# A decoder's TensorE steps without the 180 identity products that stood ahead of 134 of them

## The chip, the cores and the metric

The kernel runs on one core of one Trainium2 chip. The metric is the device time of one execution in microseconds (us). Of the kernel before, three timed executions took 1594.58, 1597.3 and 1601.17 us, median 1597.3 us. A difference of 0.5% is 8 us.

## The reference

Two decoder layers with post-normalisation on x of 16 x 256 x 256 (batch, tokens, width), with a context ctx of the same shape. Every one of the six parts is added to the running x and normalised over the width:

```
x = layernorm(x + self-attention(x, 16 heads of 16, rotary q and k))
x = layernorm(x + gated linear attention(q = x, k = v = ctx, 8 heads of 32, decay matrix, group norm))
x = layernorm(x + ffn0(x)):  act_quant(x) @ ternary(w_gate).T and w_up;  h = relu(g)**2 * u;  act_quant(h) @ ternary(w_down).T
x = layernorm(x + self-attention(x, 16 heads of 16))
x = layernorm(x + cross-attention(x, ctx, 16 heads of 16, biases))
x = layernorm(x + relu(x @ W1 + b1) @ W2 + b2),  inner width 1024
```

## The kernel before, in words

A batch element is one unit of work of 256 tokens. Four lanes each take four of the sixteen elements, one after the other, and their steps are interleaved. `lane_steps` lists the steps of one element: transposes (`xT`, `ctx`), projections (`qk`, `v`), then for each attention eight `max` steps (scores of two heads into PSUM, L785, which VectorE reduces to row maxima, L1198), `negmax`, eight `exp` steps (the scores again, shifted by the maximum, L804, which ScalarE exponentiates, L1025), `pv` (weights times values, L822), `proj`, and `norm`. Between the first and the second attention stand the linear attention (`gates`, `vm`, `turn`, `decay`, `mix`, `mixv`, `mixnorm`) and the ternary feed-forward part (`quant`, `gate`, `up`, `hT`, `down`); the element ends with `up1` and `down1`.

Five programs run side by side, one for each engine, and meet only at semaphores. On each engine the order of the lanes' steps is written out by hand as a string of lane numbers (`TURNS`), and each engine takes its steps strictly in that order. The 8 banks of PSUM are given to TensorE's 1665 uses by a second string (`PLACES`). Before a use, `claim` waits on the semaphores that say that the earlier user of those banks has been read out (`freed_by`). Then the step waits for its operands, issues its products, and the last one raises `bank_full`, on which VectorE or ScalarE waits.

A third string, `FILL`, has one digit for each of the 1665 uses: 1531 are 0, 99 are 1, 24 are 2 and 11 are 3, in all 180 in 134 places. `claim` issues that many products after its wait and before the step's own waits:

```
for _ in range(fill_at[it, name, L, occ, unit, j]):
    pe.matmul(b[:, 0:2 * P], ident, cst[:, 0:2 * P], start=True, stop=True)
```

They multiply 256 columns of constants by the identity in float32 (the trace has two instructions for each, 360 in all, line L688) and write into the bank just claimed. The step's own first product starts a new sum there, so that nothing reads them. Of the 180, 53 stand ahead of `max` steps, 17 ahead of `exp`, 14 ahead of `hT`, 11 ahead of `decay`, the rest ahead of 19 other kinds.

Of the kernel before, what the change touches and what calls it, by code (L numbers as in the profile page):

```python
# [16 lines left out]
P = 128  # L17
# [127 lines left out]
def lane_program(lane):  # L145
# [90 lines left out]
    "61430472046420630462516302305731656204620720535407271607451573673"  # L236
)


FILL = (  # L240
    "2301000000000120300100022030032101001000200000000010000000000000000010000001003001000000000100100000"
    "0000000000001000211020000200001000000001000000000001000000000001000000001100100011000001000000000000"
    "0000000000010000000201000001000000000010000000000000002010000000000000000000000000000000000000000000"
    "0000000000000000100000000010000000000000000000000000000000000000000000000000000000000000000000000000"
    "0000000000000000000000000000000000000000000000000000000000000000000000000000000000000000000000000000"
    "0002010000000000000000000000010100101100100000000000000001000000000000000000000001000101001033020000"
    "0000000001010010000000000001000000100000000000000000000000000000000000000000000000010000011000000000"
    "0000000000000000000000000000000000000000000000001000000000000000000000000000000000000000000000000000"
    "0000000000000000000000000000000000000000000000000000000000000000000000000100000000000000000000000000"
    "0000000000000000000100200000000000000000000000001011122000000001000000000000000000000000000000000000"  # L250
    "1101020012100310000000000000000000000000000000000000000000000001000000101000001000000000000000000000"
    "0000000000000001000100000000000000011000000001000100000000000000000000000000000000000000000000000000"
    "0000001000000000000000000000000000000000000000000000000000000000000000000000000000000000000000000000"
    "0000000000000000000000000000000000001100000110000000000000000100000000000000000000010000100000000000"
    "0000000002002100000000000000010100100303002010000000100000000000000000000000000000000000000010000000"
    "0000000000000000000000000213000201010000000000000000000000000000100010000000000000000000000000000000"
    "00000000000000101020000000000100000000000000000000000000000000000"
)

def engine_program(engine):  # L260

    ways = [iter([s for s in lane_program(L) if engine in PARTS[s[1]].split()]) for L in range(LANES + 1)]
    out = [next(ways[int(c)]) for c in TURNS[engine]]
    assert all(next(way, None) is None for way in ways), engine
    return out


def uses_of(step):

    it, name, L, occ, unit = step  # L270
    if name in ("pv", "mixv"):
        return [((it, name, L, occ, unit, 0), 1)] if unit % 2 == 0 else []
    width = WIDTH.get(name, 0)
    return [((it, name, L, occ, unit, 0), width)] if width else []
# [51 lines left out]
def decoder_kernel(nc, x, ctx, consts, w_qkv0, w_proj0, w_gates, b_gates, w_gate, w_up, w_down,  # L326
# [3 lines left out]
    with es:  # L330
        def sb(name, shape, dt=F32):
            return es.enter_context(nc.sbuf_tensor(name, shape, dt))
# [22 lines left out]
        cst = sb("cst", [P, C_SEL])  # L355
        ident = cst[:, C_ID:C_ID + P]
# [193 lines left out]


        use_at, user, count, places = {}, [None] * BANKS, [0] * BANKS, "".join(PLACES)
        fill_at, fills = {}, "".join(FILL)
        for step in engine_program("pe"):
            for key, width in uses_of(step):
                first = int(places[len(use_at)])
                earlier = [user[b] for b in range(first, first + width)]
                count[first] += 1
                fill_at[key] = int(fills[len(use_at)])
                use_at[key] = (first, count[first], [w for k in dict.fromkeys(earlier) if k for w in freed_by(*k)])  # L560
                user[first:first + width] = [key] * width
        assert len(use_at) == len(places) and len(user) == BANKS

        def place(it, name, L, occ, unit, j=0):
            first = use_at[it, name, L, occ, unit, j][0]
            return psum[:, BANK * first:min(BANK * first + 2 * BANK, BANK * BANKS)]
# [114 lines left out]
        def _(pe):  # L681
            def claim(it, name, L, occ, unit, j=0):
                first, _, earlier = use_at[it, name, L, occ, unit, j]
                for done, count in earlier:
                    pe.wait_ge(done, count)
                b = place(it, name, L, occ, unit, j)
                for _ in range(fill_at[it, name, L, occ, unit, j]):
                    pe.matmul(b[:, 0:2 * P], ident, cst[:, 0:2 * P], start=True, stop=True)  # L688
                return b

            def filled(ins, it, name, L, occ, unit, j=0):
                ins.then_inc(bank_full[use_at[it, name, L, occ, unit, j][0]], 1)
# [25 lines left out]
            for step in engine_program("pe"):  # L718
                it, name, L, occ, unit = step
                if name == "sums":  # L720
                    b = claim(*step)
                    pe.wait_ge(set_pool, N_POOL)
                    pe.wait_ge(scaled_w, 3)
                    filled(pe.matmul(b[:, 0:3], ones_sq, w_scale[:, :, 0], start=True, stop=True), *step)
                elif name == "ctx":
                    b = claim(*step)
                    pe.wait_ge(c_loaded[L], it * 16 + 16)
                    filled(turn_x(C[L], b), *step)
                elif name == "xT":
                    b = claim(*step)  # L730

                    def wait_tile(t):
# [6 lines left out]
                elif name == "rope":  # L739
                    b = claim(*step)  # L740
# [3 lines left out]
                    for k in range(KT):  # L744
                        ins = pe.matmul(b[:, 0:512], XT_[L][:, k, unit * P:(unit + 1) * P], W_qkv[0][:, k, 0:2 * DIM],
                                        start=(k == 0), stop=(k == KT - 1))
                    filled(ins, *step)
                elif name == "qk":
                    b = claim(*step)
# [20 lines left out]
                elif name == "v":  # L770
                    b = claim(*step)
# [6 lines left out]
                elif name == "max":  # L778
                    b = claim(*step)
# [8 lines left out]
                elif name == "negmax":  # L788
                    b = claim(*step)[:, :].bitcast(F16)
# [7 lines left out]
                elif name == "exp":  # L797
                    b = claim(*step)
# [8 lines left out]
                elif name == "pv":  # L807
                    first = (it, name, L, occ, unit - unit % 2)
                    b = place(*first) if unit % 2 else claim(*first)
# [8 lines left out]
                    for t in range(TT):  # L818
                        for j in range(4):
# [3 lines left out]
                                            start=(t == 0), stop=(t == TT - 1))  # L823
# [4 lines left out]
                elif name == "mixnorm":  # L828
                    b = claim(*step)
# [6 lines left out]
                elif name == "proj":  # L836
                    b = claim(*step)
# [4 lines left out]
                elif name == "gates":  # L842
                    b = claim(*step)
# [7 lines left out]
                elif name == "vm":  # L851
                    b = claim(*step)
                    pe.wait_ge(turned[L], nth(TURNED, it, "ctx"))
                    for t in range(TT):
                        for k in range(KT):
                            ins = pe.matmul(b[:, t * DIM + k * P:t * DIM + (k + 1) * P], CT[L][:, k, t * P:(t + 1) * P],
                                            centre, start=True, stop=True)
                    filled(ins, *step)
                elif name == "turn":
                    b = claim(*step)  # L860
# [4 lines left out]
                elif name == "decay":  # L865
                    b = claim(*step)
# [9 lines left out]
                elif name == "mix":  # L876
                    b = claim(*step)
# [10 lines left out]
                elif name == "mixv":  # L888
                    first = (it, name, L, occ, unit - unit % 2)
                    b = place(*first) if unit % 2 else claim(*first)  # L890
# [13 lines left out]
                elif name == "quant":  # L904
                    b = claim(*step)[:, :].bitcast(F16)
# [6 lines left out]
                elif name == "gate" or name == "up":  # L912
                    j = int(name == "up")
                    b = claim(*step)
# [8 lines left out]
                elif name == "hT":  # L923
                    b = claim(*step)[:, :].bitcast(F16)
# [4 lines left out]
                elif name == "down":  # L929
                    b = claim(*step)  # L930
# [4 lines left out]
                elif name == "up1":  # L935
                    b = claim(*step)
# [3 lines left out]
                    for m in range(2):  # L940
                        for k in range(KT):
                            c = (2 * unit + m) * P
                            ins = pe.matmul(b[:, m * TOK:(m + 1) * TOK], W_1[:, k, c:c + P], XT_[L][:, k, :],  # L943
                                            start=(k == 0), stop=(k == KT - 1))
                    filled(ins, *step)
                elif name == "down1":
                    b = claim(*step)
                    if unit == 0:
                        pe.wait_ge(hidden[L], nth(HIDDEN, it, "h7"))
                    for k in range(IT):  # L950
                        ins = pe.matmul(b[:, 0:DIM], hid1(L, k)[:, unit * P:(unit + 1) * P], W_2[:, k],  # L951
                                        start=(k == 0), stop=(k == IT - 1))
# [463 lines left out]
```

## Time and profile before

| | us |
|---|---|
| median of three timed executions | 1597.3 |
| the profiled execution, its own time | 1596.03 |
| its span, first to last instruction | 1594.0 |
| TensorE busy with products | 1478.0 |
| VectorE busy | 1146.6 |
| ScalarE busy | 985.3 |
| L688 (identity products) busy | 115.8 |

All rows are of that one profiled execution. Busy time of TensorE (PE) is the union of its instructions from start to modelled end; since products are pipelined, the next one can start before the end of the last, so that the distance from start to start is what a product costs its engine. PEclk is the granted share of TensorE's clock: 1.00 is 2.4 GHz, half is 1.2 GHz. A bracket behind a row of the timeline tells how long the engine was idle before it and what ended that.

### The profile page before, as it was taken

Reading aid. Unit: us, or ns where it says so; the run is one execution under the profiler, and the core shown is the slowest. Engines: PE = TensorE matmul, PEld = TensorE weight load, DVE = VectorE, ACT = ScalarE, POOL = GpSimd, SP = SyncE. Lnnn points to the kernel's source line nnn. Section 1 sums busy time; section 2 is a strip of 40 time slices with the busy share of each in tenths; the row PEclk is TensorE's granted clock in tenths of the full one; section 3 lists DMA queues with packets and bytes.
Section 4 is the critical chain, followed back from the end, with each engine's and each line's share of the span. In section 5 each row is a group of like instructions: output and inputs, shape, how many; then the busy total and the mean of one; then the engine's idle time right before and its main releaser. Section 6 shows DMA issues by size and latency. Waiting matters only on the chain. (4 is left out here: it accounts for less than half of the span.)

```text
span 1594.0 us, 31275 instructions
## 1 busy us (share of the span) xinstructions
PE 1478.0 (93%) x12244; PEld 961.6 (60%) x12266; DVE 1146.6 (72%) x2007; ACT 985.3 (62%) x1749; POOL 289.3 (18%) x277
## 2 busy tenths in 40 slices
PE   6889999999998998999999998999999999999998
PEld 3555656566675664656766565555676656565657
DVE  3987989856468797865656789876655789986642
ACT  1477666765657755585465865765645686666662
POOL 5121110122221110102222111102122221011010
PEclk8999999999999998999999999999999999999999
DMA  7420243433322112343341121334333202143310
GB/s 252 144 74 28 61 123 111 137 95 108 102 72 61 46 62 59 118 123 106 88 119 54 28 60 30 101 114 116 111 96 93 68 15 67 41 131 109 107 38 30
DMA packets 142721, 139.49 MB, mean 88 GB/s; under 512 B 12914, under 2 KB 128370, under 8 KB 142578
## 3 DMA queue, kind: packets, MB, share of 16 engines
q1 hardware_dynamic: 139714, 131.34, 28.8%
q10 hardware_dynamic: 2864, 6.16, 1.2%
q8 instruction: 100, 1.64, 0.4%
q14 instruction: 43, 0.35, 0.1%
HBM read 68.91 MB, written 42.99 MB: 70 GB/s over the span
## 5 line engine op out<-in xcount | busy, mean ns | idle before, releaser
L1198 DVE TENSOR_REDUCE nm<-psum 128x4 f16<-128x1024 f32 x384 | 453.7, 1223 | 114.4 <-PE psum L785 113.3
L1025 ACT ACTIVATE PB<-psum 128x1024 f32<-128x1024 f32 x288 | 287.5, 1023 | 96.6 <-PE psum L804 94.7
L822 PE MATMUL psum<-PB,V 128*32 128x256 f32 x2304 | 204.7, 385 | 8.8 <-ACT PB L1025 5.1
L1357 POOL TENSOR_TENSOR YX<-YX 128x512 f32<-128x512 f32 x48 | 60.9, 1269 | 598.1 <-ACT YX L1034 598.0
L785 PE MATMUL psum<-QK 48*128 48x256 f16 x1536 | 134.3, 274 | 30.7 <-DMA QK<-heads_dram 10.3
L804 PE MATMUL psum<-QK 49*128 49x256 f16 x1536 | 138.1, 274 | 8.7 <-DVE nm L1198 3.7
L1363 POOL TENSOR_TENSOR XO<-XO,row_b 128x512 f32<-128x512 f32 x80 | 102.5, 1287 | 171.8 <-ACT YX L997 171.8
L688 PE MATMUL psum<-cst 128*128 128x256 f32 x360 | 115.8, 426 | 9.0 <-DMA cst<-in_consts 3.2
L785 PEld LDWEIGHTS psum<-QK 48*128 48x128 f16 x1536 | 57.3, 94 | 102.3 <-issue 52.1
L943 PE MATMUL psum<-YX,W 128*128 128x256 f32 x512 | 118.9, 385 | 0.1
L951 PE MATMUL psum<-W,PB 128*128 128x256 f32 x512 | 117.8, 384 | 0.0
L822 PEld LDWEIGHTS psum<-PB,V 128*32 128x32 f32 x2304 | 77.9, 109 | 65.3 <-issue 18.4
L804 PEld LDWEIGHTS psum<-QK 49*128 49x128 f16 x1536 | 53.8, 94 | 102.5 <-issue 60.0
L1025 ACT ACTIVATE YX<-psum 128x1024 f32<-128x1024 f32 x96 | 98.0, 1023 | 20.4 <-PE psum L804 20.1
L1138 DVE TENSOR_SCALAR XO<-YX,mv,rstd 128x256 f32<-128x256 f32 x192 | 80.5, 462 | 36.1 <-ACT rstd L973 36.0
L943 PEld LDWEIGHTS psum<-YX,W 128*128 128x128 f32 x512 | 94.7, 190 | 18.5 <-issue 4.8
L951 PEld LDWEIGHTS psum<-W,PB 128*128 128x128 f32 x512 | 96.9, 192 | 14.0 <-issue 0.8
L822 PE MATMUL psum<-YX,V 128*32 128x256 f32 x768 | 102.2, 387 | 2.7 <-ACT PB L1025 2.5
L1029 ACT ACTIVATE U<-psum 128x512 f32<-128x512 f32 x112 | 66.8, 597 | 51.3 <-PE psum L822 41.7
L712 PE MATMUL psum<-W_o,YX 128*128 128x256 f32 x384 | 93.8, 387 | 1.3 <-POOL YX L1357 1.0
L997 ACT ACTIVATE YX<-psum 128x512 f32<-128x512 f32 x80 | 47.9, 598 | 59.2 <-PE psum L699 40.9
L688 PEld LDWEIGHTS psum<-cst 128*128 128x128 f32 x360 | 61.6, 198 | 35.0 <-issue 12.0
(172 smaller groups left out, 2702.9 us busy)
## 6 DMA issues: line engine op xcount, KB each, us to landing
QK<-heads_dram SPq DMA_DIRECT2D x96, 512.0 KB, 3.9
heads_dram<-U SPq DMA_DIRECT2D x288, 128.0 KB, 2.0
YX<-U SPq DMA_DIRECT2D x192, 128.0 KB, 3.4
XO<-in_x SPq DMA_DIRECT2D x16, 256.0 KB, 4.2
YX<-in_ctx SPq DMA_DIRECT2D x16, 256.0 KB, 3.6
out<-XO SPq DMA_DIRECT2D x16, 256.0 KB, 2.5
W<-in_w SPq DMA_DIRECT2D x2, 1024.0 KB, 7.0
heads_dram<-PB ACTq DMA_DIRECT2D x4, 256.0 KB, 8.9
```

The lines of the kernel that those rows point to most:

```text
L688: pe.matmul(b[:, 0:2 * P], ident, cst[:, 0:2 * P], start=True, stop=True)
L712: ins = pe.matmul(bank[:, t * DIM:(t + 1) * DIM], xt(k)[:, t * P:(t + 1) * P], w[:, k], start=(k == 0), stop=(k == n - 1))
L785: ins = pe.matmul(b[:, e * 512 + t * TOK:e * 512 + (t + 1) * TOK], QS[L][r, unit, t * P:(t + 1) * P], KS[L][r, unit, :], start=True, stop= ...
L804: ins = pe.matmul(b[:, e * 512 + t * TOK:e * 512 + (t + 1) * TOK], KS[L][r, unit, t * P:(t + 1) * P], QS[L][r, unit, :], start=True, stop= ...
L822: ins = pe.matmul(b[SLOT * j:SLOT * j + SLOT, at:at + TOK], value(L, t, e, u), src, start=(t == 0), stop=(t == TT - 1))
L943: ins = pe.matmul(b[:, m * TOK:(m + 1) * TOK], W_1[:, k, c:c + P], XT_[L][:, k, :], start=(k == 0), stop=(k == KT - 1))
L951: ins = pe.matmul(b[:, 0:DIM], hid1(L, k)[:, unit * P:(unit + 1) * P], W_2[:, k], start=(k == 0), stop=(k == IT - 1))
L1025: act.activation(weights_of(L, unit), b[:, 0:1024], ACT.Exp, scale=HD ** -0.5)\
L1029: act.activation(flat2(U[L][:, unit - 1:unit + 1, :]), b[:, 0:512], ACT.Copy).then_inc(u_ready[L], 1)
L1138: dve.tensor_scalar(stream(L, it)[:, t], Y[L][:, t], mv[L][:, t, 0:1], rstd[L][:, t:t + 1], ALU.subtract, ALU.mult).then_inc(x_ready[L], 1)
L1198: dve.tensor_reduce(nm[L][:, :, :, unit].rearrange("p t e -> p e t"), b[:, 0:1024].rearrange("p (e t k) -> p e t k", e=2, t=TT), AX.X, ALU ...
L1363: pool.tensor_tensor(stream(L, it), stream(L, it), row_b[:, occ:occ + 1, :].to_broadcast([P, TT, DIM]), ALU.add).then_inc(xb_ready[L], 1)
```

## The change

The string `FILL`, the table `fill_at` and the loop in `claim` go. `TURNS`, `PLACES`, every wait and every other instruction stay.

```
-FILL = (
-    "2301000000000120300100022030032101001000200000000010000000000000000010000001003001000000000100100000"
...
-)
...
-        fill_at, fills = {}, "".join(FILL)
...
-                fill_at[key] = int(fills[len(use_at)])
...
-                b = place(it, name, L, occ, unit, j)
-                for _ in range(fill_at[it, name, L, occ, unit, j]):
-                    pe.matmul(b[:, 0:2 * P], ident, cst[:, 0:2 * P], start=True, stop=True)
-                return b
+                return place(it, name, L, occ, unit, j)
```

Line numbers of TensorE's program fall by 25: L785 becomes L760, L804 becomes L779, L822 becomes L797. On VectorE, ScalarE, GpSimd and SyncE the instructions and their order are the same.

On TensorE, near 1447 us of the span, lanes 0 and 2 are in `exp` steps and lane 3 in `max` steps (QK0, QK2, QK3 are the heads' q and k of those lanes; the semaphores in brackets are those waited for). Before:

```order
L688 MATMUL psum<-cst 128x256 [waits max_done3]
L688 MATMUL psum<-cst 128x256
L804 MATMUL psum<-QK0 128x256 x4
L785 MATMUL psum<-QK3 128x256 [waits exp_done0]
L785 MATMUL psum<-QK3 128x256 x3
L688 MATMUL psum<-cst 128x256 [waits max_done3]
L804 MATMUL psum<-QK0 128x256 x4
L785 MATMUL psum<-QK3 128x256 [waits max_done3]
L785 MATMUL psum<-QK3 128x256 x3
L688 MATMUL psum<-cst 128x256 [waits exp_done0]
L804 MATMUL psum<-QK2 128x256 [waits nm_row2]
```

On the same engine at the same place now:

```order
L779 MATMUL psum<-QK0 128x256 [waits max_done3]
L779 MATMUL psum<-QK0 128x256 x3
L760 MATMUL psum<-QK3 128x256 [waits exp_done0]
L760 MATMUL psum<-QK3 128x256 x3
L779 MATMUL psum<-QK0 128x256 [waits max_done3]
L779 MATMUL psum<-QK0 128x256 x3
L760 MATMUL psum<-QK3 128x256 [waits max_done3]
L760 MATMUL psum<-QK3 128x256 x3
L779 MATMUL psum<-QK2 128x256 [waits nm_row2,exp_done0]
```

The identity products are gone, and the wait for the bank (`max_done3`, `exp_done0`) is now held by the step's own first product; the order of the steps is the same.

A second place on TensorE, near 1521 us, with lane 2 in `exp` and lane 3 in `max` steps, before:

```order
L688 MATMUL psum<-cst 128x256 [waits u_ready1,y_ready0]
L785 MATMUL psum<-QK3 128x256 x4
L804 MATMUL psum<-QK2 128x256 [waits nm_row2,nmT_ready2,max_done3]
L804 MATMUL psum<-QK2 128x256 x3
L688 MATMUL psum<-cst 128x256 [waits max_done3]
L804 MATMUL psum<-QK2 128x256 x4
L785 MATMUL psum<-QK3 128x256 [waits exp_done1,exp_done2]
```

and now:

```order
L760 MATMUL psum<-QK3 128x256 [waits u_ready1,y_ready0]
L760 MATMUL psum<-QK3 128x256 x3
L779 MATMUL psum<-QK2 128x256 [waits nm_row2,nmT_ready2,max_done3]
L779 MATMUL psum<-QK2 128x256 x3
L779 MATMUL psum<-QK2 128x256 [waits max_done3]
L779 MATMUL psum<-QK2 128x256 x3
L760 MATMUL psum<-QK3 128x256 [waits exp_done1,exp_done2]
```

Here too only the products of L688 are gone, and each wait has passed to the first product behind it.

## Rows read from the trace of the kernel before

**Rows 1.** The page: busy time of each engine, and granted clock in 40 slices.

```profile
PE 1478.0 (93%) x12244; PEld 961.6 (60%) x12266; DVE 1146.6 (72%) x2007; ACT 985.3 (62%) x1749; POOL 289.3 (18%) x277
...
PEclk8999999999999998999999999999999999999999
```

**Rows 2.** The page, costliest groups: two lines (busy, mean ns, idle before, releaser).

```profile
L1198 DVE TENSOR_REDUCE nm<-psum 128x4 f16<-128x1024 f32 x384 | 453.7, 1223 | 114.4 <-PE psum L785 113.3
...
L688 PE MATMUL psum<-cst 128*128 128x256 f32 x360 | 115.8, 426 | 9.0 <-DMA cst<-in_consts 3.2
```

**Rows 3.** Busy by stretch: length, PE, PEld, DVE, ACT, POOL, clock, DMA, GB/s; four summed.

```profile
290.00:480.00 190.00, 186.03 (x1522) 124.44 (x1524) 115.76 (x177) 117.98 (x200) 42.17 (x36) 1.00 0.34 99
...
sum 786.00, PE 721.37 PEld 458.17 DVE 687.63 ACT 513.68 POOL 133.79; mean PE 180.34 PEld 114.54 DVE 171.91 ACT 128.42 POOL 33.45
```

**Rows 4.** Busy time by stretch, L688 alone: single stretches, four summed.

```profile
0.00:24.00 24.00, 4.84 (x10) 3.07 (x10) 0.75 0.94 286
290.00:480.00 190.00, 1.40 (x4) 0.60 (x4) 1.00 0.34 99
1288.00:1594.00 306.00, 22.95 (x76) 12.55 (x76) 1.00 0.24 70
...
sum 786.00, PE 96.20 PEld 52.25; mean PE 24.05 PEld 13.06
```

**Rows 5.** Busy time in 14 short places dense with L688, all engines.

```profile
1441.00:1451.00 10.00, 9.61 (x76) 5.50 (x76) 10.00 (x11) 5.04 (x9) 1.10 (x2) 1.00 0.36 111
...
sum 112.00, PE 101.06 PEld 63.09 DVE 101.46 ACT 65.33 POOL 22.78; mean PE 7.22 PEld 4.51 DVE 7.25 ACT 4.67 POOL 1.63
```

**Rows 6.** L688 alone: one place, the four places behind 1288 us summed, all 14 summed.

```profile
1441.00:1451.00 10.00, 5.92 (x20) 3.31 (x20) 1.00 0.36 111
sum 29.00, PE 15.86 PEld 8.94; mean PE 3.96 PEld 2.24
...
sum 112.00, PE 49.20 PEld 27.30; mean PE 3.51 PEld 1.95
```

**Rows 7.** Timeline of TensorE near 1448 us (start, length, what).

```profile
1448.46 0.70 PE L688 MATMUL psum<-cst 128*128 128x256 f32 x2
1449.09 0.39 PE L804 MATMUL psum<-QK 49*128 49x256 f16 x4
```

**Rows 8.** The chain of waits from 1440 to 1480 us (start, length, what).

```profile
1445.50 6.88 DVE nm L1198 x6
...
1471.40 0.63 PE psum L688 x2
...
1475.30 0.63 PE psum L688 x2
```

**Rows 9.** Timeline of VectorE behind the place at 1441 to 1451 us.

```profile
1455.43 1.23 DVE L1198 TENSOR_REDUCE nm<-psum 128x4 f16<-128x1024 f32 x1 [1.94 <-PE psum L785]
```

**Rows 10.** TensorE and its granted clock in the five slices where it fell.

```profile
160.00:200.00 40.00, 37.03 (x283) 0.96 0.22 60
520.00:560.00 40.00, 37.71 (x330) 0.96 0.21 58
600.00:640.00 40.00, 34.41 (x271) 0.83 0.21 60
840.00:880.00 40.00, 37.43 (x308) 0.96 0.24 67
960.00:1000.00 40.00, 34.30 (x285) 0.91 0.15 48
```

**Rows 11.** TensorE busy in 5 us ahead of six falls: one row, all summed.

```profile
546.00:551.00 5.00, 4.48 (x36) 1.00 0.01 2
...
sum 30.00, PE 17.81; mean PE 2.97
```

**Rows 12.** Timeline of TensorE at a low clock: one identity product.

```profile
606.48 1.22 PE L688 MATMUL psum<-cst 128*128 128x256 f32 x2
```

More of the change, by code:

```diff
@@ L236 @@
     "61430472046420630462516302305731656204620720535407271607451573673"
-)
-FILL = (
-    "2301000000000120300100022030032101001000200000000010000000000000000010000001003001000000000100100000"
[L242 to L257, printed above, removed]
 )
```

## Prediction

> **What bounds the kernel now.** I read the page first. TensorE is busy for 93% of the span, VectorE for 72% and ScalarE for 62% [rows 1], so TensorE looks like the bound; but 115.8 us of its 1478.0 are the identity products that go [rows 2]. Without them it would be busy for at most 1362 us, 85%. The next question is where they stand. The busy times by stretch answer it: 96.2 of the 115.8 us lie in four stretches of together 786 us (24 to 290, 480 to 620, 870 to 1060 and 1260 to 1450 us) [rows 4]. There VectorE is busy for 687.6 us, 87%, and TensorE for 721.4 us, of which 625.2 us or 80% are its own work [rows 3]. In the stretches between, of which 290 to 480 us is shown, TensorE has 186.0 of 190 us and VectorE 115.8 [rows 3]; hardly any products stand there, 1.4 us in that one [rows 4]. So the products stand where VectorE is the busier engine once they are taken off, and not where TensorE sets the pace.
>
> Within the four stretches I looked at 14 short places where they are densest (49 to 57, 97 to 102, 128 to 138, 189 to 199, 483 to 487, 507 to 515, 561 to 567, 568 to 577, 896 to 907, 954 to 966, 1336 to 1340, 1360 to 1370, 1441 to 1451 and 1519 to 1524 us). Of 112 us there, VectorE is busy for 101.5, 91%, and at 1441 to 1451 us for all 10 [rows 5]; the products are 49.2 of TensorE's 101.1 us [rows 5, 6].
>
> The chain of waits is whole only behind 1288 us, which is its limit here. In that part it goes through the dense place at 1441 us on VectorE (six reductions in a row, 6.88 us), although products stand beside them, and meets products only twice, at 1471 and 1475 us, for 0.63 us each [rows 8].
>
> **The change part by part.** Nothing is added and nothing is moved against anything else. The waits that a product carried pass to the first instruction of the step behind it, which stood right behind it on the same engine; no DMA and no queue is touched. There are two terms, TensorE's time that comes free and its clock.
>
> *Time that comes free.* One product alone delays the step behind it by 0.63 us (from 1448.46 to 1449.09 us) [rows 7]. All together occupy 115.8 us. I take them in three lots. 4.8 us lie in the first 24 us, when the inputs are being loaded (DMA share 0.94) [rows 4]: worth nothing. 49.2 us lie in the 14 places; the cover there is VectorE, busy for 91%, and if that cover were gone they would count. 61.8 us are left (115.8 - 4.8 - 49.2). What share of them is on the path I can read only behind 1288 us: 2 x 0.63 = 1.26 us of 7.1 us (22.95 less the 15.86 in its four dense places) [rows 4, 6, 8], 18%. That would be 11 us of the 61.8. Reckoned over all the products of that part, dense ones too, it is 1.26 of 22.95, 5.5%, or 6 us of 111. From both sides: at the least nothing, since other chains may run just behind; at the most some 17 us (second rival). I take 8 us, between 6 and 11.
>
> *The clock.* This is what can be lost. The granted clock falls from 2.4 to 1.2 GHz in five slices of 40 us, which lose 0.04, 0.04, 0.17, 0.04 and 0.09 of it [rows 10]; 0.38 x 40 = 15.2 us of full clock are gone there, in six falls (two of them lie in the slice from 600 us), 2.5 us a fall. At the low clock a product takes 1.22 us in place of 0.70 [rows 7, 12]. Ahead of the six falls TensorE was busy for 17.8 of 30 us [rows 11], 59%, and in one of them for 4.48 of 5. In the 14 places it would do, without the products, 51.9 of 112 us, 46% [rows 5, 6]: less than it did ahead of the falls on average. So I expect new falls there, about ten. Each costs TensorE 2.5 us, but while VectorE has more to do than TensorE, half speed still feeds it: at 1441 to 1451 us 3.7 us of TensorE's own work are left in 10 [rows 5, 6]. What counts is the low clock that lasts beyond such a place, and at its edge TensorE is awaited at once: VectorE waits 1.94 us for L785 at 1455 us [rows 9]. I put 40% of the 2.5 us on the path, 10 x 1.0 = 10 us. Bounds: nothing, if VectorE hides all, and 14 x 2.5 = 35 us, if all fall and all counts. The value taken is nearer to the lower one because the chain at the dense place that it shows is VectorE's [rows 8].
>
> The Trainium skill has two sentences that pull apart here ("TensorE: Matmul & The Clock Gate"). Its section "HAM oscillation — how this bites in real kernels" lays the falls to long idle gaps between bursts of products; by that none of these places falls, since without the products the pauses stay short, and the sum would be -8 us. Its section "A second HAM failure mode: psum-queue depth-cycling" tells of a kernel whose TensorE pauses often and briefly between groups of products, and whose clock swings all the same; by that all 14 may fall. The trace agrees rather with the second, since one fall came after 4.48 busy us of 5 [rows 11]; it is the first rival's mechanism.
>
> *Sum.* -8 + 10 = +2 us on the profiled execution's own 1596.0 us (its span of 1594.0 and 2.0 around it), 1598 us. That execution is 1.3 us below the median of the three timed ones, 1597.3; on the median the forecast is 1599 us, 0.1% above.
>
> **The rivals.** *The clock decides.* The 14 places lie where TensorE hands over to VectorE in small groups, and a low clock there not only delays the next group but empties VectorE's queue. Then most of 35 us counts, say 25, and 25 - 8 = +17 us, 1614 us. For it speaks that VectorE's largest waits by far are for L785, 113.3 us in all [rows 2], so that slower products there show at once. Against it speaks that VectorE is 91% busy in these places [rows 5], and that TensorE arrives earlier by the products left out. It decides from about six falls that count in full (6 x 2.5 = 15 us, against 8 gained and 8 that can be measured).
>
> *The products themselves were in the way.* 53 of the 180 stand straight ahead of a `max` step, that is, between the wait for the bank and the scores for which VectorE waits 113.3 us [rows 2]. At 115.8 / 180 = 0.64 us each these are 34 us; if half of them fall into such a wait, 17 us come back. With little lost on the clock, 4 us, since the places are VectorE's, that is -13 us, 1584 us. For it speaks that TensorE is late right behind the dense place (1.94 us waited) [rows 9]; against it the chain, which meets a product only twice in 306 us and passes the dense place at 1441 us on VectorE [rows 8].
>
> That the change does not do what it says is no case here: 180 products go from one engine and nothing else differs.
>
> **How the numbers follow.** About 0.5%, 8 us, is what a measurement of this kernel can tell from no change. Chances: the forecast, both terms small and nearly equal, 0.42; the clock decides 0.32; the products were in the way 0.26. The first falls within 0.5%, the second is slower, the third faster. The likeliest case has 1589 to 1606 us as its own range (8 us gained and nothing lost, to 17 us lost and 8 gained). Eight times in ten the time should lie between 1584 and 1617 us: the lower end is the centre of the faster rival, the upper end a little above that of the slower one. The bounds of the unknown (17 us gained and none lost, 35 lost and none gained) reach beyond both, 1580 and 1632.
>
> **What the changed profile would show.** If the free time is mostly handed back, TensorE's busy time falls by some 90 to 115 us, less what a lower clock adds, with the span nearly the same, and its waits for VectorE's reductions L1198 grow by the difference. If the clock falls as I expect, about ten more slices show less than full clock, above all those that hold 49 to 57, 568 to 577, 954 to 966, 1360 to 1370 and 1441 to 1451 us. If the places are VectorE's, its busy share in them stays near 91%; the clock rival would show it falling, and its wait for L785 growing beyond 113 us. The third case would show that wait shrinking by 10 us or more, and the clock as before. The forecast is wrong if the clock keeps its level throughout, or if the span moves by more than 8 us either way.

## The result and the profile after

| | before | after |
| --- | --- | --- |
| time, median (runs) | 1596.7 us (4) | 1628.9 us (4, 1624.2 to 1633.5) |
| ratio, 95% interval | | 1.0196 [1.0168, 1.0225] |
| profiled execution's own time, span | 1596.0, 1594.0 us | 1633.5, 1631.5 us |
| mean granted clock | 0.986 | 0.945 |

The change costs 32 us, 2.0%; in the profiled executions it is 37.5 us, because that of the kernel after is the slowest of its four. The page of the kernel after, engines and granted clock in 40 slices, beside [rows 1]:

```profile
PE 1446.7 (89%) x11906; PEld 929.4 (57%) x11906; DVE 1144.2 (70%) x2007; ACT 986.2 (60%) x1749; POOL 289.3 (18%) x277
...
PEclk9787999999999878989999897999999999898989
```

VectorE, ScalarE and GpSimd do what they did. TensorE lost 115.8 us of products but only 31.3 us of busy time (1478.0 to 1446.7): its own work takes 84.5 us longer (1446.7 less 1478.0 - 115.8 = 1362.2). It also idles 68.8 us more (184.8 us of the span against 116.0). 84.5 + 68.8 - 115.8 = 37.5 us, the loss in the profiled pair. Three groups after (busy, mean ns, idle before and its releaser), the first beside [rows 2]; before, the second had 204.7 us busy and 8.8 idle, the third 134.3 and 30.7:

```profile
L1173 DVE TENSOR_REDUCE nm<-psum 128x4 f16<-128x1024 f32 x384 | 454.0, 1223 | 121.4 <-PE psum L760 120.5
...
L797 PE MATMUL psum<-PB,V 128*32 128x256 f32 x2304 | 212.6, 398 | 15.0 <-ACT PB L1000 8.2
L760 PE MATMUL psum<-QK 48*128 48x256 f16 x1536 | 139.9, 284 | 47.0 <-DVE nm L1173 16.8
```

VectorE's reductions wait for the scores a little longer, 120.5 us in place of 113.3. The clock shows where the rest is. TensorE in slices of 40 us of the kernel after (busy, granted clock, DMA share, GB/s), beside [rows 10]:

```profile
40.00:80.00 40.00, 29.20 (x182) 0.76 0.42 124
80.00:120.00 40.00, 31.83 (x316) 0.88 0.32 94
120.00:160.00 40.00, 34.70 (x257) 0.71 0.09 28
160.00:200.00 40.00, 34.94 (x296) 0.96 0.23 60
520.00:560.00 40.00, 35.75 (x327) 0.87 0.07 14
600.00:640.00 40.00, 35.06 (x255) 0.74 0.15 47
960.00:1000.00 40.00, 29.86 (x230) 0.87 0.22 60
...
840.00:880.00 40.00, 38.66 (x290) 1.00 0.31 93
```

Before, the clock fell six times within the program (plus once while the inputs were loaded, [rows 4]); now it falls 23 times. (For the loading, the profile of the kernel after shows the full clock. But four products of L674 take 1.06 us at 24.6 us and another four 0.60 us at 31.4 us, the same as in the kernel before inside that fall and behind it. So the low clock of the loading seems to be missing in the profile of the kernel after, and in its mean of 0.945.) The busy times of all engines within just these 23 falls, three of them and all summed (length, then PE, PEld, DVE, ACT, POOL, clock, DMA share, GB/s):

```profile
119.20:129.40 10.20, 10.20 (x49) 5.92 (x52) 4.87 (x6) 4.12 (x13) 2.53 (x3) 0.50 0.01 2
...
699.50:709.70 10.20, 9.34 (x52) 5.16 (x54) 6.66 (x6) 3.00 (x4) 0.00 (x0) 0.50 0.08 30
...
1556.20:1566.50 10.30, 8.70 (x61) 4.06 (x62) 5.51 (x7) 5.55 (x7) 1.26 (x1) 0.50 0.22 45
sum 180.90, PE 161.74 PEld 91.36 DVE 128.55 ACT 85.46 POOL 27.34; mean PE 7.03 PEld 3.97 DVE 5.59 ACT 3.72 POOL 1.19
```

180.9 us at 1.2 GHz are 90 us of full clock lost, against 15.2 us before [rows 10]: 75 us more, the loading aside. And while the clock is low, TensorE is busy for 161.7 of 180.9 us, 89%, and VectorE for 128.6, 71%. The falls come behind pauses of TensorE (61% busy in the 5 us ahead of them, shown further down), but they last into its work.

One fall can be followed step by step. TensorE in the kernel before, by its timeline (start, length, what), behind the dense place at 1519 to 1524 us:

```profile
1523.23 0.39 PE L785 MATMUL psum<-QK 48*128 48x256 f16 x4
...
1523.90 1.07 PE L822 MATMUL psum<-PB,V 128*32 128x256 f32 x16
...
1528.19 1.99 PE L712 MATMUL psum<-W_o,YX 128*128 128x256 f32 x8
1530.11 0.39 PE L804 MATMUL psum<-QK 49*128 49x256 f16 x4
```

and the same four steps after:

```profile
1556.49 0.61 PE L760 MATMUL psum<-QK 48*128 48x256 f16 x4 [0.35 <-DVE nm L1173]
...
1558.27 1.93 PE L797 MATMUL psum<-PB,V 128*32 128x256 f32 x16 [0.74 <-DVE nm L1173]
...
1564.64 2.87 PE L687 MATMUL psum<-W_o,YX 128*128 128x256 f32 x8
1567.44 0.39 PE L779 MATMUL psum<-QK 49*128 49x256 f16 x4
```

The first of them starts 33.3 us later than before, the last one 37.3: this one fall, 5.1 us of full clock, costs 4.0 us. Going through all falls in this way (the start of the same product in the two traces, at both edges of each fall), the kernel after falls behind by 45 us within them, by at least 1 us in 17 of the 23, and outside them it catches up by 8. Thirteen of the falls touch one of the 14 dense places of the prediction: 51 us of full clock, 26 us of time. The ten others, 39 us of full clock, cost 19 us.

### The profile page after: what moved, and what is told of

Read it like the earlier page. It is cut to its first block and busy times, and to the rows that moved or that the text cites. A ratio compares the mean times of both kernels' runs of the same rounds, so it can differ in the third digit from the quotient of the medians.

```text
span 1631.5 us, 30637 instructions
## 1 busy us (share of the span) xinstructions
PE 1446.7 (89%) x11906; PEld 929.4 (57%) x11906; DVE 1144.2 (70%) x2007; ACT 986.2 (60%) x1749; POOL 289.3 (18%) x277
## 5 line engine op out<-in xcount | busy, mean ns | idle before, releaser
L1173 DVE TENSOR_REDUCE nm<-psum 128x4 f16<-128x1024 f32 x384 | 454.0, 1223 | 121.4 <-PE psum L760 120.5
L797 PE MATMUL psum<-PB,V 128*32 128x256 f32 x2304 | 212.6, 398 | 15.0 <-ACT PB L1000 8.2
L760 PE MATMUL psum<-QK 48*128 48x256 f16 x1536 | 139.9, 284 | 47.0 <-DVE nm L1173 16.8
L779 PE MATMUL psum<-QK 49*128 49x256 f16 x1536 | 143.5, 284 | 16.0 <-DVE nm L1173 5.2
L760 PEld LDWEIGHTS psum<-QK 48*128 48x128 f16 x1536 | 59.7, 97 | 117.7 <-issue 43.1
L797 PEld LDWEIGHTS psum<-PB,V 128*32 128x32 f32 x2304 | 80.0, 112 | 73.6 <-issue 23.4
L779 PEld LDWEIGHTS psum<-QK 49*128 49x128 f16 x1536 | 56.1, 97 | 111.7 <-issue 57.2
L797 PE MATMUL psum<-YX,V 128*32 128x256 f32 x768 | 104.8, 394 | 4.2 <-ACT PB L1000 4.0
L687 PE MATMUL psum<-W_o,YX 128*128 128x256 f32 x384 | 101.9, 412 | 3.0 <-POOL YX L1332 1.9
L1179 DVE TENSOR_TENSOR YX<-psum,XO 128x512 f32<-128x512 f32 x48 | 33.1, 689 | 78.1 <-issue 47.3
L687 PEld LDWEIGHTS psum<-W_o,YX 128*128 128x128 f32 x384 | 75.4, 205 | 20.5 <-issue 6.7
```

The costliest lines, as they stand in the source:

```text
L687: ins = pe.matmul(bank[:, t * DIM:(t + 1) * DIM], xt(k)[:, t * P:(t + 1) * P], w[:, k], start=(k == 0), stop=(k == n - 1))
L760: ins = pe.matmul(b[:, e * 512 + t * TOK:e * 512 + (t + 1) * TOK], QS[L][r, unit, t * P:(t + 1) * P], KS[L][r, unit, :], start=True, stop= ...
L779: ins = pe.matmul(b[:, e * 512 + t * TOK:e * 512 + (t + 1) * TOK], KS[L][r, unit, t * P:(t + 1) * P], QS[L][r, unit, :], start=True, stop= ...
L797: ins = pe.matmul(b[SLOT * j:SLOT * j + SLOT, at:at + TOK], value(L, t, e, u), src, start=(t == 0), stop=(t == TT - 1))
L1173: dve.tensor_reduce(nm[L][:, :, :, unit].rearrange("p t e -> p e t"), b[:, 0:1024].rearrange("p (e t k) -> p e t k", e=2, t=TT), AX.X, ALU ...
```

## The experiments

All kernels compute the whole reference; they differ from the kernel before in the identity products alone. Each was timed beside the kernel before, in three groups: *small*, *early*, *late* and *double* (median of the kernel before 1595.1 us); *half*, *trim*, *cols32* and *shift* (1596.9 us); *dense14*, *mixed* and *shifthalf* (1599.0 us).

**Is it the clock, and what holds it?**

*small*: all 180 products stay in their places, but each streams 4 columns in place of 256.

```
-                    pe.matmul(b[:, 0:2 * P], ident, cst[:, 0:2 * P], start=True, stop=True)
+                    pe.matmul(b[:, 0:4], ident, cst[:, 0:4], start=True, stop=True)
```

> The 180 identity products stand again at their places, but each streams 4 columns in place of 256, so that nearly all of its time is the loading of the identity (weight loads of L688 took 189 ns each before, two for a product: near 0.4 us, as the product took). Theory A (they kept TensorE's clock up by streaming): the clock falls as in the changed kernel, mean 0.94 to 0.96, and the time is the changed kernel's or up to 10 us above, 1625 to 1640 us. Theory B (they held TensorE back so that it stayed in step with the order written for the other engines): 1592 to 1602 us, near before, whatever the clock does.

Measured: 1634.2 us, 1.0251 [1.0214, 1.0287], as slow as without any products. Its page (granted clock; the profiled execution took 1621.5 us, the shortest of four):

```profile
PEclk9899999999999988899999897999999999898999
```

Its products by engine (L688, busy and mean ns):

```profile
L688 PE MATMUL psum<-cst 128*128 128x4 f32 x360 | 66.5, 273 | 10.5 <-DMA cst<-in_consts 3.1 <-DVE nm L1198 2.5 <-ACT PB L1025 1.1
...
L688 PEld LDWEIGHTS psum<-cst 128*128 128x128 f32 x360 | 59.7, 219 | 36.9 <-issue 14.8 <-DVE nm L1198 7.0 <-DMA cst<-in_consts 3.1
```

The instructions, their number, the waits that they carry and the weight loads are those of before; only the streaming is gone, and the clock (0.958 here, 0.950 on average over the four) and the time go with it. So it is neither the removal of instructions nor where a wait is held that costs the time. And a busy time in the profile is no measure of it: these products still count 66.5 us. One rival is left, that their shorter time lets the steps behind them come too early; *half* below speaks against it: there the products count 76.1 us, hardly more, and the clock and the time are near those of before.

*cols32*: 256 columns again, but against 32 columns of the identity.

```
-                    pe.matmul(b[:, 0:2 * P], ident, cst[:, 0:2 * P], start=True, stop=True)
+                    pe.matmul(b[0:32, 0:2 * P], ident[:, 0:32], cst[:, 0:2 * P], start=True, stop=True)
```

> The 180 products stream 256 columns as before, but against 32 columns of the identity in place of 128, so that each writes 32 rows of PSUM; their time is as before. Theory A with streaming as what holds the clock: low clock for 30 to 50 us, 1592 to 1600 us. If it is the number of cells at work that holds it (a quarter of before): low clock for 100 us or more, 1615 to 1635 us.

Measured: 1598.8 us, 1.0013 [0.9986, 1.0039]. The granted clock over its page:

```profile
PEclk8999999999999998999999999999999999999999
```

Slice by slice this is the line of the kernel before [rows 1], with a quarter of the weight columns in use.

*half*: 128 columns for each product.

```
+                    pe.matmul(b[:, 0:P], ident, cst[:, 0:P], start=True, stop=True)
```

> All 180 products at their places, with 128 columns in place of 256: half of the streaming, so about half of the time. Doubling them cost 51 us with the clock nearly always up, so their time is not free. Theory A (the kernel before balances two prices, the products' time and the clock): if half the streaming still holds the clock in most places (low clock for 30 to 60 us), 10 to 20 us less time than before come back and the kernel is at 1580 to 1592 us; if it does not hold (100 us or more at the low clock, as with 4 columns, 139 us), 1605 to 1620 us. Theory E (the first copy of the products lies in real waits and costs nothing, only the second one does): no gain even with the clock up, 1593 to 1600 us.

Measured: 1601.8 us, 1.0032 [1.0007, 1.0057]; clock of the profiled execution 0.981, 0.983 on average over the ten, against 0.987 of the kernel before. With half of the columns the clock is nearly that of before, and the TensorE time set free (115.8 us become 76.1) buys nothing: the kernel is 0.3% slower.

**Where is the time lost?**

*early* and *late*: only the products of the first 165 uses of banks (up to some 170 us), or only those behind.

```
-                fill_at[key] = int(fills[len(use_at)])
+                fill_at[key] = int(fills[len(use_at)]) if len(use_at) < 165 else 0     # early
+                fill_at[key] = int(fills[len(use_at)]) if len(use_at) >= 165 else 0    # late
```

> The products stand only ahead of the first 165 uses of PSUM, up to about 170 us of the span. The steps of the changed kernel lag those of before by 15.9 us at 163 us, and by 37.4 us at the end. Theory A, in its local form (each place costs what the clock loses there and nothing comes back later): 15 to 17 us less than the changed kernel, 1610 to 1616 us, with no fall between 25 and 165 us. Theory C (what falls later depends on when TensorE happens to arrive, and a shift of a few us redraws all falls): the falls behind 170 us are at other places than in the changed kernel, and the time lies anywhere from 1600 to 1630 us.

> The complement: products from the 166th use on, none up to about 170 us. Theory A, local: the lag of 15.9 us at 163 us stays and nothing is added, 1609 to 1615 us (1596.7 + 16), six falls or so between 25 and 165 us, few behind. Theory C: the products stand where TensorE's pauses were before, the pauses now come elsewhere or at other moments, and falls stay: 1620 us or more.

Measured: *early* 1615.0 us, 1.0118 [1.0090, 1.0147]; *late* 1614.0 us, 1.0101 [1.0055, 1.0148]. TensorE's busy time and clock in the two parts, of the kernel before:

```profile
0.00:166.00 166.00, 139.64 (x1099) 0.96 0.39 120
166.00:1590.00 1424.00, 1338.35 (x11146) 0.99 0.30 84
```

after:

```profile
0.00:166.00 166.00, 121.83 (x852) 0.84 0.39 119
166.00:1590.00 1424.00, 1288.71 (x10890) 0.96 0.30 83
```

*early*:

```profile
0.00:166.00 166.00, 138.12 (x1093) 0.96 0.39 120
166.00:1590.00 1424.00, 1291.53 (x10835) 0.96 0.29 83
```

and *late*:

```profile
0.00:166.00 166.00, 119.78 (x874) 0.86 0.39 119
166.00:1590.00 1424.00, 1339.22 (x11220) 0.99 0.30 83
```

Each part has the clock of before where its products stand and that of after where they don't. The two losses, 1.2% and 1.0%, add up to that of the whole change, 2.0%, within their intervals, and both times lie in the range of the local form of theory A. About half is lost in the first tenth of the program, where 52 of the products stood, most of the rest behind 480 us. Nothing that is lost early is given back later: *late* is 14 us behind at 170 us and 17.5 at the end.

*dense14*: only the 85 products in the 14 dense places of the prediction stay.

```
-    "2301000000000120300100022030032101001000200000000010000000000000000010000001003001000000000100100000"
+    "0000000000000000000000022030030000000000000000000000000000000000000000000000003001000000000000000000"
...
```

> Only the 85 products in the 14 dense places that the prediction named stay; 95 in 80 other places go. The prediction looked for falls in those places alone: by that the clock holds, low clock 30 to 60 us, and the time is that of before or a little less, 1589 to 1599 us. Theory A with what leaving out 73 showed (falls at 80 and 121 us, outside the 14 places, 12.7 us lost by 125 us, nothing won behind): the falls come where the single products were, low clock for 80 us or more, 1608 to 1622 us.

Measured: 1613.9 us, 1.0081 [1.0048, 1.0114]. So the 95 products elsewhere are worth some 13 us of the 32, and the 85 in the dense places the other 19, if the two add up as those of *early* and *late* do. TensorE and its clock in *dense14*, in slices that lie mostly outside the 14 places:

```profile
60.00:100.00 40.00, 30.90 (x300) 0.87 0.43 125
...
600.00:640.00 40.00, 33.66 (x249) 0.74 0.18 56
660.00:700.00 40.00, 36.05 (x302) 0.87 0.49 134
```

and the first and the third of them in the kernel before:

```profile
60.00:100.00 40.00, 33.55 (x339) 1.00 0.45 126
660.00:700.00 40.00, 36.62 (x354) 1.00 0.47 137
```

The second has 0.83 there [rows 10]. In *dense14* the clock falls at places in which the prediction had looked for no falls.

*trim*: 73 products out, those of the first 24 us and those in stretches where TensorE was busy without them; 107 stay.

```
-    "2301000000000120300100022030032101001000200000000010000000000000000010000001003001000000000100100000"
+    "0000000000000000000100002030030101000000200000000000000000000000000010000001000001000000000000000000"
...
```

> 73 of the 180 products are left out: those of the first 24 us, and those in stretches where TensorE is busy for most of the time without them; 107 products in 76 places stay, among them all in the dense places. Theory A: the clock is held where it would have fallen, low clock for 30 to 60 us as before, and the time of 73 products comes back in part: 73 x 0.64 = 47 us, by the share that doubling showed (51 of 116 us, 44%) up to 20 us, so 1577 to 1592 us. Theory C (any shift redraws the falls): new falls where the 73 were, 1600 to 1620 us.

Measured: 1604.5 us, 1.0046 [1.0019, 1.0072]. TensorE and its clock:

```profile
80.00:120.00 40.00, 33.24 (x298) 0.83 0.33 96
120.00:160.00 40.00, 37.54 (x315) 0.87 0.09 28
```

The kernel before has 1.00 in both slices. In this execution, the slowest of the ten, most of the loss comes from falls there: at 170 us it is 12.7 us behind, at the end 18.1. Behind the 165th use, at some 170 us, 45 products were left out, and no time was won by it.

**What does a product's own time cost?**

*double*: every count doubled. *shift*: every count moved to the next use of a bank, so that a product stands one step late. *shifthalf*: the same with 128 columns. *mixed*: 256 columns up to use 165 (without the first five products), 128 behind. Shown is the line that sets the counts; *shifthalf* and *mixed* also change the number of columns in the loop.

```
-                fill_at[key] = int(fills[len(use_at)])
+                fill_at[key] = 2 * int(fills[len(use_at)])                                  # double
+                fill_at[key] = int(fills[len(use_at) - 1])                                  # shift, shifthalf
+                fill_at[key] = (int(fills[len(use_at)]), 2 * P if len(use_at) < 165 else P) # mixed
```

> Every digit doubled: 360 products, some 116 us more of TensorE's time. What a product costs by itself: the steps of the changed kernel gained on those of before nowhere by more than 2 us, some 8 to 10 us in all where the lag shrank. Theory A: another 8 to 15 us lost for the time of the products, some 3 to 8 us won where the clock still fell before (30 us at half clock, most of it gone now): 1597 to 1608 us, mean clock 0.985 to 0.995. Theory D (the products stand in TensorE's waits and cost nothing, as the dense places let me think): 1588 to 1595 us.

> Every digit moved on by one use: the 180 products stand one step later in TensorE's order, still in the same stretches. Theory A (only how much TensorE does in a stretch matters, not where in it): 1592 to 1605 us, low clock for 30 to 60 us. Theory B (they hold single steps back to their place): 1610 us or more, although the clock is up.

> Products one use later, as in the run before (1629 us with a mean clock of 0.981), but of 128 columns. If it is their time that cost 32 us at the wrong steps, about half of it goes: 1609 to 1618 us, with the clock above 0.97. If the place alone spoils the order whatever the length: 1624 us or more.

> Products of 256 columns ahead of the first 165 uses (without the five of the first 24 us), of 128 columns from there on. With 128 columns throughout, the steps lagged by 5.8 us at 125 us and won 6.7 us back by the end, with the clock up from 125 us on. If the time of the products costs a little everywhere (theory A): 1588 to 1594 us. If products in their places are free and the 6.7 us were the luck of one execution (theory E): 1594 to 1600 us.

Measured: *double* 1645.9 us, 1.0316 [1.0287, 1.0346]; *shift* 1629.0, 1.0196 [1.0159, 1.0234]; *shifthalf* 1622.4, 1.0146 [1.0094, 1.0198]; *mixed* 1604.5, 1.0047 [1.0018, 1.0075]. *double* has the best clock of all, 0.990, and is the slowest: the second copy costs 51 us (1645.9 - 1595.1), of which 25.9 show in VectorE's wait for the scores (139.2 against 113.3). In the profiled execution 6 of 51 us are lost within falls, read as above; so the rest is the products' own time, which no longer fits, as it seems, into the waits that hold the first copy. Its page, clock and that wait:

```profile
PEclk8999999999999999999999999999999999999999
...
L1198 DVE TENSOR_REDUCE nm<-psum 128x4 f16<-128x1024 f32 x384 | 456.5, 1223 | 140.9 <-PE psum L785 139.2
```

*shift* loses as much as the whole change does, at a clock of 0.981 in the profiled execution and 0.987 on average over its four, which is that of the kernel before. Here most of the time isn't lost by the clock: of the 36 us of the profiled execution 14 are lost within its falls, read as above, and 22 outside them. Its products (busy, mean ns, idle before them and its releasers):

```profile
L688 PE MATMUL psum<-cst 128*128 128x256 f32 x360 | 117.2, 431 | 23.7 <-DVE nm L1198 6.9 <-ACT PB L1025 4.8 <-DVE PB L1303 3.3
```

In the kernel before TensorE idled 9.0 us ahead of its products [rows 2], here 23.7, and VectorE waits 130.0 us for the scores in place of 113.3. The reading for which this speaks is that they no longer fill a wait of their step for an operand, but start late themselves and delay the step that comes next; no run tests it by itself. With half of the columns a part of that comes back (1622.4 against 1629.0 us), but the clock of that kernel is lower too (0.976), so how much of the loss of *shift* is the products' length stays open. *mixed* is 0.5% slower than the kernel before. The times of *double*, *half*, *shifthalf* and *mixed* lie in none of the ranges expected for them.

No kernel tried is faster than the kernel before.

**All executions together.** Each execution has its span and its granted clock, and span x (1 - clock) is the full clock that it lost. Over 107 executions of ten kernels (all but *double*, *shift* and *shifthalf*, which lose time in another way too) the time rises by 0.53 us for each us of it (correlation 0.92); over the 46 of the kernel before alone, which spread from 1589.5 to 1607.5 us, by 0.91 (0.88). The kernel before lost 21.5 us on average, the kernel after 79.3 (the profiled execution, with 90, the most); 57.8 x 0.53 = 31 us, of 32 measured. Fitted without the kernel after the line gives the same 31. With the 0.91 it would be 53, so that slope is one of the scatter of one kernel and doesn't carry over; why the two differ is open.

## Why the prediction was wrong

The forecast was hardly any change, 1599 us; the first rival, *the clock decides*, came, and harder than its 1614 us: at 1629 the time lies between that and the bound of 1632.

**The step that failed is the clock's term**, "I expect new falls there, about ten", and with it +10 us: by the starts of the steps the falls cost 45 us. Its places were right, its extent was not. These are the dense places in the kernel after, found by the same steps (all engines, as in [rows 5]); one of them, then all 14 summed:

```profile
1473.30:1483.40 10.10, 6.37 (x56) 2.79 (x56) 10.10 (x11) 5.72 (x10) 1.14 (x2) 0.72 0.44 142
...
sum 121.90, PE 80.51 PEld 47.20 DVE 106.09 ACT 69.65 POOL 24.42; mean PE 5.75 PEld 3.37 DVE 7.58 ACT 4.97 POOL 1.74
```

In 12 of the 14 the clock is below 1.00, and the losses by length and clock sum to 26.5 us of full clock, where the prediction put 10 x 2.5 = 25. These places together became 9.9 us longer (121.9 against 112). But 75 us more than before were lost, not 25. Two things were left out:

- *A fall outlasts its place.* The mean of the six falls before, 2.5 us of full clock, was carried over; the 23 of after have 3.9 (90/23). The 13 that touch a dense place hold 51 us of full clock, about half of it outside these places; the one followed above goes on until 1566.5 us, 7.9 us behind its place, through other work.
- *Falls elsewhere.* The 61.8 us of products outside the 14 places were looked at only for what their absence would win (18% of it, some 11 us). That they held the clock too wasn't asked. Ten of the 23 falls touch no dense place, 39 us of full clock, and *dense14* shows that these products are worth some 13 us.

**The share of 40%** was near: 45 of 90 us by the steps' starts, 0.53 by the executions. That is partly luck, since it was reckoned for falls that VectorE covers. Its reasoning holds for the place that it was read from. VectorE in the kernel after, where it ran from 1445.42 us before:

```profile
1477.76 8.21 DVE L1173 TENSOR_REDUCE nm<-psum 128x4 f16<-128x1024 f32 x7
1489.24 1.23 DVE L1173 TENSOR_REDUCE nm<-psum 128x4 f16<-128x1024 f32 x1 [3.27 <-PE psum L760]
```

Half speed feeds VectorE through seven reductions without a gap, and right behind them its wait has grown from 1.94 us [rows 9] to 3.27: 1.3 us for this fall (1.9 by the starts of TensorE's steps), where 1.0 was forecast for an average one. The chains of waits show the handover, before (behind the six reductions of [rows 8]) and after:

```profile
1452.42 1.07 PE psum L822 x16
```

```profile
1483.60 1.24 DVE nm L1173
1484.84 0.04 issue
1484.88 1.94 PE psum L797 x16
```

Both leave VectorE and go on through the same sixteen products: 1.07 us before, 1.94 after, at 1.2 GHz. What failed was taking VectorE's 91% [rows 5] as the cover for all of them: the low clock doesn't stay in those places, and over all falls VectorE is busy for 71% and TensorE for 89%.

**Time that comes free, -8 us.** Outside the falls the kernel after catches up by 8 us, as many as forecast. But *small*, read in the same way, catches up by 9 us outside its falls (35 us lost in them, 25 at the end), though 66.5 us of its products still stand there; so the 8 needn't be the products' time. The line over all executions leaves nothing for it, and *half*, *trim* and *mixed*, which free 32 to 47 us of TensorE (by their products' busy time), win nothing. It lies between 0 and 8 us; which it is stays open, and that the 8 came is no proof of the term. The second rival, *the products were in the way*, falls with that: in their places they are nearly free, and the wait for the scores grew by 7 us instead of shrinking by 10.

**The pause ahead of a fall.** The prediction took from [rows 11] that TensorE was busy for 59% of the 5 us ahead of falls, and 46% without products in the dense places. After, TensorE's busy time in 5 us ahead of each of the 23 falls (whole microseconds, ending up to one before the fall), one row and the sum:

```profile
499.00:504.00 5.00, 4.28 (x52) 1.00 0.47 144
...
sum 115.00, PE 70.35; mean PE 3.06
```

61%, and again one with over 85%: so the comparison of 46% with 59% gave the dense places rightly as endangered and said nothing of the others. By the second of the two sections of the Trainium skill that the prediction weighed ("TensorE: Matmul & The Clock Gate", "A second HAM failure mode: psum-queue depth-cycling") a TensorE that pauses often and briefly has a swinging clock; the trace agrees, with 12 of 14 places and 23 falls. The pauses were short indeed: in the 10 us ahead of a fall the longest is 3.6 us at the first of the 23 and at most 2.1 us at the others.

**What the profile was to show.** TensorE's busy time was to fall by 90 to 115 us less what the clock adds; it fell by 31.3, since the clock added 84.5. VectorE's share in the dense places stayed high (106.1 of 121.9 us, 87%), as forecast, and its wait grew beyond 113 us, as the first rival said. The loss fits neither half alone: VectorE did hide the falls where it was read, and they cost outside.

## What to carry to other kernels

Products that look idle may be paying for the clock: before taking them out, price them by what TensorE's other work would cost at 1.2 GHz, everywhere they stand and not only where they are dense, and assume that a fall lasts into the work behind it. Where such products stand counts too: here they cost next to nothing in their places, and 32 us one use later, at the same mean clock. And compare executions of one kernel by their granted clock first: it may explain both the scatter and the difference.

## What was unexpected of the hardware

- With 32 columns of weights in place of 128 the granted clock and the time stayed (0.985 and 0.986 in the profiled executions; 1598.8 against 1596.9 us). With 4 columns streamed and the same weight loads they didn't (0.958; 1634.2 us), though the profile counts TensorE as busy for 1476.0 us, nearly the 1478.0 of before.
- The scatter of the kernel before, 1589.5 to 1607.5 us on the same inputs, goes with its granted clock (correlation 0.88).
- A fall can stand behind a transfer's delay. At 350 us TensorE waits 1.86 us for a load of QK which in the kernel before was there in time, then works at the low clock for a few us, and 3.6 us are lost in a stretch that otherwise keeps its pace. *late* shows the same once, 2.27 us waited at 317 us and the low clock behind it; that the wait brought the fall is not tested. TensorE's timeline before (no idle time of note), then after, with work behind the wait that takes 1.89 us before:

```profile
332.40 0.39 PE L785 MATMUL psum<-QK 48*128 48x256 f16 x4
```

```profile
350.25 0.39 PE L760 MATMUL psum<-QK 48*128 48x256 f16 x4 [1.86 <-DMA QK<-heads_dram]
...
352.70 2.90 PE L687 MATMUL psum<-W_x,CT 128*128 128x256 f32 x8
```
